# Attention scores over all 128 rows, a mask joined in thirds, and another order in V2, in a fused two-layer graph network

## What was changed

- A score tile was three matmuls over 64 rows, one head on rows 0 to 63 and the other on rows 64 to 127. It becomes two matmuls over 128 rows: `q_both` holds a head's high part on one half of the rows and its low part on the other, `twice` holds K's high (then low) part on both halves. The product low by low is now computed too. The banks' counts of readiness go by head instead of by pair.
- In F2 ScalarE and VectorE write these tiles in halves: two ops each per Q unit, four each for the first four K units. The other four K units are laid out by 32 transfers from SBUF to SBUF.
- The mask is joined by thirds of 128 queries, between the first logits; it was joined in one piece ahead of V2's splits.
- V2 runs unit by unit for six units (was four) and by tiles for the last two. The six groups of scores stand behind tiles 6, 8, 10, 12, 14, 16 of 24 (were 6, 8, 10, 12, 18, 20). V2's evictions come after the sixth softmax.
- The first two WO units are split in V2, the other two in the loop at steps 12 and 18, their low parts at 21 and 22.
- Five counts (were six) are issued alone, and in the loop two more.

```diff
-ALONE = 6
+ALONE = 5
+COUNTS_IN_HEADS = tuple(g for g in range(24) if g % 2 or g >= 20)
-SCORE_BEHIND = (6, 8, 10, 12, 18, 20)
-NARROW = 4
-WO_STEPS = (9, 12, 15, 18)
+SCORE_BEHIND = (6, 8, 10, 12, 14, 16)
+NARROW = 6
+OUTER = 6
+WO_STEPS = (12, 18)
+WO_LATE = (21, 22)
...
+            def lay_k(p):
+                for e in range(2):
+                    for low in range(2):
+                        twice, to = twice_at(p, e, low)
+                        for half in range(2):
+                            sp.dma_start(twice[rows_of(half), to].bitcast(F32),
+                                         k_part(p, low)[rows_of(e), :].bitcast(F32)).then_inc(laid[p - RING], 16)
+            sp.wait_ge(unit_done, U_V2)
+            lay_k(4)
+            lay_k(5)
+            sp.wait_ge(score_done, 2 * 4 * NT)
+            lay_k(6)
+            lay_k(7)
...
-                for _ in range(COUNTS_IN_V2[g_] if g_ < EARLY else g_ % 2):
+                for _ in range(COUNTS_IN_V2[g_] if g_ < EARLY else g_ in COUNTS_IN_HEADS):
...
             softmax(3)
+            split_unit(U_WO)
+            softmax(4)
+            split_unit(U_WO + 1)
+            softmax(5)
             take_v(0)
-            softmax(4)
             take_v(1)
-            softmax(5)
...
+            v.wait_ge(mask_loaded, 32)
+            join_mask(0)
+            logits(0)
+            join_mask(1)
+            logits(1)
+            join_mask(2)
+            sums(0)
             next_lo(U_V2 + RING)
             next_lo(U_V2 + RING + 1)
-            logits(0)
-            logits(1)
-            sums(0)
             next_lo(U_V2 + RING + 2)
...
-                for n, (l, r) in enumerate(((t2_hi, t2_hi), (t2_hi, t2_lo), (t2_lo, t2_hi))):
-                    for e in range(2):
-                        q = slice(DH * e, DH * (e + 1))
-                        last = mm(score_bank(g, e)[:, 0:N], l[q, sq], r[q, sk], start=n == 0, stop=n == 2)
-                last.then_inc(score_done, 1)
+                if t == 0 and p >= RING:
+                    pe.wait_ge(laid[p - RING], 128)
+                for e in range(2):
+                    q = (2 * p + e) * N + t * P
+                    for low in range(2):
+                        twice, k = twice_at(p, e, low)
+                        last = mm(score_bank(g, e)[:, 0:N], q_both[:, q:q + P], twice[:, k], start=low == 0, stop=low == 1)
+                    last.then_inc(score_done, 1)
...
-            for k in range(RING):
+            for k in range(OUTER):
...
-                for k in range(RING, KT):
+                for k in range(OUTER, KT):
```

More of the change, by code:

```diff
@@ L142, in build @@
         pt_lo = sb("pt_lo", 2 * NT * N, F32R, z1 + 6 * NT * N * 4)
-        o_hi = sb("o_hi", ACTS, F32R, z1b + ACTS * 4)
-        o_lo = sb("o_lo", ACTS, F32R, z1b + 2 * ACTS * 4)
+        o_at = z1b + ACTS * 4
+        o_hi = sb("o_hi", 2 * ACTS - N, F32R, o_at)
+        o_lo = sb("o_lo", 2 * ACTS - N, F32R, o_at + N * 4)
+        twice_c = sb("twice_c", ACTS, F32R, o_at)
         a_cnt = sb("a_cnt", R * NT * N, F32, z1)
@@ L161, in build @@
         keys = [sb("keys_a", KEY * P, F32, z2 + ACTS * 4), sb("keys_b", (EC - KEY) * P, F32, z2 + 3 * ACTS * 4)]
-        t2_hi = sb("t2_hi", 2 * ACTS, F32R, z2)
-        t2_lo = sb("t2_lo", 2 * ACTS, F32R, z2 + 2 * ACTS * 4)
+        q_both = sb("q_both", 2 * ACTS, F32R, z2)
+        twice_b = sb("twice_b", ACTS, F32R, z2 + 2 * ACTS * 4)
+        k_plain = sb("k_plain", ACTS, F32R, z2 + 3 * ACTS * 4)
         a_hi = sb("a_hi", R * NT * N, F32R, z2)
@@ L176, in build @@
         xt_lo = sb("xt_lo", ACTS, F32R, z3 + ACTS * 4)
+        twice_a = sb("twice_a", ACTS, F32R, z3 + ACTS * 4)
         v2_hi = sb("v2_hi", ACTS, F32R, z3)
@@ L272, in build @@
         v_ready = sem("v_ready")
+        laid = [sem(f"laid{j}") for j in range(RING)]
         score_done = sem("score_done")
@@ L382, in score_bank, with rows_of, k_part, twice_at @@
             return bank[(2 if g < NARROW or g % 2 else 0) + e]
+        def rows_of(half):
+            return slice(half * DH, (half + 1) * DH)
+        def k_part(p, low):
+            at = (2 * (p - RING) + low) * N
+            return k_plain[:, at:at + N]
+        def twice_at(p, e, low):
+            tile = (twice_a, twice_b, twice_c, twice_b)[p // 2]
+            at = (p % 2 * 4 + 2 * e + low) * N
+            return tile, slice(at, at + N)
+        def o_col(k):
+            return (k + KT // 2) % KT * 2 * N
         def logit_slot(n):
@@ L452, in _ @@
                     load(i * RING + j, j)
-            sp.wait_ge(score_done, PAIRED)
+            def lay_k(p):
[11 more added lines that the diff above has]
+            lay_k(7)
+            sp.wait_ge(score_done, 2 * PAIRED)
             sp.dma_start(x1[:, :], x_nat).then_inc(xres_loaded, 16)
@@ L704, in _, with take_half @@
                 split_next(2 * 2, j)
[L705 to L709, removed]
-                else:
[L711 to L717, removed]
+            def take_half(to, u, e):
+                return a.activation(to, bank[u % RING][rows_of(e), 0:N], ACT.Identity, bias=bias_col[rows_of(e), u:u + 1])
+            act.wait_ge(mask_placed, len(EARLY_GROUPS))
+            act.wait_ge(late_placed, len(LATE_GROUPS))
+            act.wait_ge(count_placed, len(COUNT_GROUPS))
+            for j in range(KT):
+                act.wait_ge(unit_done, U_F2 + j + 1)
+                for e in range(2):
+                    last = take_half(q_both[rows_of(e), (2 * j + e) * N:(2 * j + e + 1) * N], U_F2 + j, e)
+                last.then_inc(f_hi, 1)
+                split_next(U_F2 // RING, j)
+            for p in range(KT):
+                u = U_F2 + KT + p
+                act.wait_ge(unit_done, u + 1)
+                if p < RING:
+                    for e in range(2):
+                        twice, to = twice_at(p, e, 0)
+                        for half in range(2):
+                            last = take_half(twice[rows_of(half), to], u, e)
+                else:
+                    last = a.activation(k_part(p, 0), bank[u % RING][:, 0:N], ACT.Identity, bias=bias_col[:, u:u + 1])
+                last.then_inc(f_hi, 1)
+                split_next(2 + U_F2 // RING, p)
             def take_v(t):
@@ L744, in take_o @@
                 act.wait_ge(pv_done, 2 * NT * (p + 1))
-                a.activation(o_hi[:, p * N:(p + 1) * N], bank[7][:, 0:N], ACT.Identity,
+                a.activation(o_hi[:, o_col(p):o_col(p) + N], bank[7][:, 0:N], ACT.Identity,
                              bias=bias_col[:, 5 * KT + p:5 * KT + p + 1]).then_inc(o_hi_made, 1)
@@ L769, in _ @@
                 if g in WO_STEPS:
-                    split_unit(U_WO + WO_STEPS.index(g))
+                    split_unit(U_WO + 2 + WO_STEPS.index(g))
                 if g >= TAKE and (g - TAKE) % NT == 0:
@@ L952, in take_tile, with take_half_lo @@
                 v.wait_ge(f_hi, u + 1)
-                if u < U_F2:
-                    hi, lo = t1_hi[:, u * N:(u + 1) * N], t1_lo[:, u * N:(u + 1) * N]
-                else:
-                    hi, lo = (t2[:, (u - U_F2) * N:(u - U_F2 + 1) * N] for t2 in (t2_hi, t2_lo))
-                d.scalar_tensor_tensor(lo, bank[u % RING][:, 0:N], bias_col[:, u:u + 1], hi,
-                                       ALU.add, ALU.subtract).then_inc(f_lo, 1)
+                p = u - U_F2 - KT
+                if U_F2 <= u < U_F2 + KT:
+                    for e in range(2):
+                        s = slice((2 * (u - U_F2) + e) * N, (2 * (u - U_F2) + e + 1) * N)
+                        last = take_half_lo(q_both[rows_of(1 - e), s], u, e, q_both[rows_of(e), s])
+                elif 0 <= p < RING:
+                    for e in range(2):
+                        twice, hi = twice_at(p, e, 0)
+                        for half in range(2):
+                            last = take_half_lo(twice[rows_of(half), twice_at(p, e, 1)[1]], u, e, twice[rows_of(e), hi])
+                else:
+                    hi, lo = (t1[:, u * N:(u + 1) * N] for t1 in (t1_hi, t1_lo)) if u < U_F2 else \
+                        (k_part(p, low) for low in range(2))
+                    last = d.scalar_tensor_tensor(lo, bank[u % RING][:, 0:N], bias_col[:, u:u + 1], hi,
+                                                  ALU.add, ALU.subtract)
+                last.then_inc(f_lo, 1)
+            def take_half_lo(to, u, e, hi):
+                return d.scalar_tensor_tensor(to, bank[u % RING][rows_of(e), 0:N], bias_col[rows_of(e), u:u + 1], hi,
+                                              ALU.add, ALU.subtract)
             def find_same(row, key, to, n):
@@ L1015, in _, with join_mask @@
                     find_group(k, row, key, group, sum(c1 - c0 for _, _, _, (c0, c1), _ in finds[:i]), placed)
[L1017 to L1021, removed]
+            def join_mask(t):
+                s = slice(t * N, (t + 1) * N)
+                d.scalar_tensor_tensor(mask_kept[:, s], mask_late[:, s], ABSENT / 2, mask[:, s], ALU.is_le, ALU.mult)
```

(45 more changed lines are left out.)

## What the kernel has to compute

```python
q = x @ wq.T + bq; k = x @ wk.T + bk; v = x @ wv.T + bv              # "F1", 24 units
q2 = (q @ wiq.T + biq).reshape(N, H, D).transpose(1, 0, 2)           # "F2", 8 units
k2 = (k @ wik.T + bik).reshape(N, H, D).transpose(1, 0, 2)           # "F2", 8 units
v2 = (v @ wiv.T + biv).reshape(N, H, D).transpose(1, 0, 2)           # "V2", 8 units
mask = _build_mask(edge_index, edge_type, edge_type_weights, x.dtype)  # (N, N)
scores = jnp.einsum('hnd,hmd->hnm', q2, k2) * scale + mask[None]
attn = jax.nn.softmax(scores, axis=-1)
out = jnp.einsum('hnm,hmd->hnd', attn, v2)
out = out.transpose(1, 0, 2).reshape(N, OUT_F) @ wo.T + bo           # "WO", 8 units
# afterwards, in the second layer, per relation r:
sums = jax.ops.segment_sum(msgs * mask[:, None], dst, num_segments=n)
```

## Baseline

| what | us |
|---|---|
| median of three runs | 756.33 (754.16 to 756.34) |
| the profiled execution, its span | 757.29, 755.6 |
| TensorE busy over the span | 740.0 (98%) |
| 140.00 to 173.00 (most of F2): TensorE, VectorE, ScalarE, GpSimd busy | 33.00, 14.65, 12.24, 26.45 |
| 173.00 to 213.50 (V2): the same | 39.55, 19.82, 17.17, 21.09 |
| 213.50 to 223.40 (first steps of the loop): the same | 7.42, 7.15, 4.87, 7.61 |
| 223.40 to 240.00 (loop): the same | 16.44, 13.77, 15.31, 14.00 |
| 240.00 to 262.00 (loop): the same | 22.00, 21.24, 20.25, 17.93 |
| TensorE's scores waiting for VectorE's logits, in V2 (line 1354) | 0.9, once |
| VectorE's op of the form `o_lo` (128x384, from a bank, with a bias) | 0.608 each |
| ScalarE's op of the form `o_hi` (128x384, from a bank, with a bias) | 0.582 each |
| a split of a weight unit: ScalarE, VectorE | 1.059, 1.223 each |

### One profiled run, no edit

One profiled execution on the slowest core, in us unless ns is written; L12 is line 12 of the kernel. 1 busy time (PEld: TensorE's weight loads), 2 busy tenths in 40 slices (PEclk: granted clock), 3 DMA queues, 4 the chain that ended last, 5 costly groups with the idle time before them and its releaser, 6 DMA issues.

```text
span 755.6 us, 10540 instructions
## 1 busy us (share of the span) xinstructions
PE 740.0 (98%) x3724; PEld 642.6 (85%) x3724; DVE 391.4 (52%) x814; ACT 296.8 (39%) x469; POOL 401.3 (53%) x265
## 2 busy tenths in 40 slices
PE   9999999999989999999999999999999999999994
PEld 7999999997767788878888888888888888888883
DVE  6799994446359937792241423232232423232975
ACT  5663333434459833743233232232232332324312
POOL 2047887884568844365444544544544544445941
PEclk9999999999999999999999999999999999999998
DMA  8984455546310154934233233232232332324302
GB/s 322 416 318 134 117 140 139 139 113 182 77 1 1 16 209 112 382 121 141 84 112 111 83 111 106 88 111 99 96 111 90 104 111 87 108 83 167 112 28 84
DMA packets 36055, 97.58 MB, mean 129 GB/s; under 512 B 12150, under 2 KB 13943, under 8 KB 35510
## 3 DMA queue, kind: packets, MB, share of 16 engines
q1 hardware_dynamic: 26064, 92.42, 34.8%
q0 software_dynamic: 9616, 4.61, 4.4%
q10 hardware_dynamic: 342, 0.13, 0.1%
HBM read 89.59 MB, written 7.55 MB: 129 GB/s over the span
## 4 chain that ended last, share of the span: by engine, by line
PE 70%; DMA 10%; POOL 7%; DVE 7%; issue 4%; ACT 1%; SPq 0%; POOLq 0%; DVEq 0%; ACTq 0%
PE bank L1270 19%; PE bank L1272 18%; PE bank L1271 18%; DMA count_table<-found,place_at 7%; PE bank L1529 5%; PE bank L1526 4%; POOL count_table L552 3%; DVE junk L963 3%; DMA raw<-weights 3%; DVE w_lo L901 2%; POOL mask_table L528 2%; POOL late_table L540 2%; PE bank L1368 2%; PE bank L1292 1%; PE bank L1354 1%
## 5 line engine op out<-in xcount | busy, mean ns | idle before, releaser
L502 POOL TENSOR_TENSOR w_lo<-raw,w_hi 128x1024 fp32r<-128x1024 f32 x84 | 211.0, 2515 | 208.6 <-ACT w_hi L648 180.6
L648 ACT ACTIVATE w_hi<-raw 128x1024 fp32r<-128x1024 f32 x100 | 105.8, 1058 | 201.2 <-PE bank L1272 197.1
L1272 PE MATMUL bank<-w_hi,mean_lo 128*128 128x512 f32 x378 | 148.3, 392 | 0.0
L1271 PE MATMUL bank<-w_lo,mean_hi 128*128 128x512 f32 x378 | 148.2, 392 | 0.0
L1270 PE MATMUL bank<-w_hi,mean_hi 128*128 128x512 f32 x378 | 147.0, 389 | 0.0
L1210 DVE TENSOR_TENSOR bank<-bank,rcount 128x384 f32<-128x384 f32 x64 | 36.2, 566 | 194.0 <-PE bank L1529 193.8
L552 POOL DMA_INDIRECT count_table<-found,place_at x51 | 86.7, 1701 | 49.1 <-DMA count_table<-found,place_at 41.5
L1272 PEld LDWEIGHTS bank<-w_hi,mean_lo 128*128 128x128 f32 x378 | 70.9, 188 | 14.9
L1271 PEld LDWEIGHTS bank<-w_lo,mean_hi 128*128 128x128 f32 x378 | 70.9, 188 | 13.7
L1270 PEld LDWEIGHTS bank<-w_hi,mean_hi 128*128 128x128 f32 x378 | 71.0, 188 | 13.4
L901 DVE TENSOR_TENSOR w_lo<-raw,w_hi 128x1024 fp32r<-128x1024 f32 x51 | 62.3, 1222 | 12.4 <-ACT w_hi L648 6.5
(11 more groups left out here) (219 smaller groups left out, 1409.8 us busy)
## 6 DMA issues: line engine op xcount, KB each, us to landing
raw<-weights SPq DMA_DIRECT2D x137, 512.0 KB, 3.3
count_table<-nothing SPq DMA_DIRECT2D x8, 576.0 KB, 14.0
a_hi<-count_table SPq DMA_DIRECT2D x1, 4608.0 KB, 14.7
ahead<-weights SPq DMA_DIRECT2D x4, 512.0 KB, 11.7
keys_b<-key_row POOLq DMA_DIRECT2D x1, 1728.0 KB, 15.5
raw<-weights SPq DMA_DIRECT2D x6, 256.0 KB, 7.7
keys_a<-key_row POOLq DMA_DIRECT2D x1, 1536.0 KB, 10.8
x<-x_nat SPq DMA_DIRECT2D x1, 1536.0 KB, 6.8
```

What stands on the lines that cost most here:

```text
L502: g.tensor_tensor(w_lo[:, s], raw[:, s], w_hi[:, s], ALU.subtract).then_inc(lo_split, 1)
L648: a.activation(w_hi[:, s], raw[:, s], ACT.Copy).then_inc(hi_split, 1)
L1271: mm(dst, l_hi, r_lo, start=False, stop=False)
L1272: return mm(dst, l_lo, r_hi, start=False, stop=stop)
```

## On the chip

The kernel now needs 0.71% more time.

The changed kernel took 760.77 us (median of 12), the kernel before 756.34 us beside it: 1.0071 of it, with a 95% interval of 1.0051 to 1.0090. It is slower, by 0.5 to 0.9%. The profiled execution took 760.34 us, its span is 758.6 us (755.6 before).

A forecast was written before the change was run, and what follows sets the result against it. The prediction took TensorE, 98% busy, to bound the kernel. It summed 3.6 + 2.2 = 5.8 us off 756.3 to 750.4 us, between 746.8 and 754.2; faster by over 0.3% 0.79, within 0.3% 0.13, slower 0.08.

The forecast's parts named there:

- The score form: In the loop, a group of scores gains 0.16 us at best; fifteen groups still follow, for about 2.2 us.
- WO splits taken out of the loop: In the loop, they relieve VectorE (21.24 of 22.00 us busy) and keep TensorE from being held there; no time given.
- The wait at the fourth group's transposes: 2.47 us before a transpose awaiting GpSimd's probabilities; one count fewer brings them 3.6 us forward, TensorE 3.6 us ahead behind it.
- V2 becomes 2 us shorter: In V2, 0.9 us of waiting for first logits goes, and six score groups lose form changes, about 1.2 us.
- F2 has room: In F2, twenty more ops of 0.6 us make VectorE's 14.65 into 27 of 33 us, ScalarE's 12.24 into 24.
- The strongest way to the other side: Copies and weight loads lengthen eleven counts' transfers by 0.7 us each; probabilities 8 us later, 758 us; slower overall 0.08.
- 3.6 + 2.2 = 5.8 us off: Whole kernel: 3.6 us ahead behind the transpose's wait plus 2.2 us from the loop's score groups, off 756.3 us.

## Review

### Why the prediction was wrong

I forecast 750.4 us and faster by 0.8%; it was slower by 0.71%. The main cause of the measured outcome is the place of TensorE's code, which the prediction did not look at: with 48 matmuls fewer, the code behind a branch at 340 us shifted by 92 instructions, and TensorE stood 2.17 us nine matmuls behind the branch and then ran at half clock until 348 us, 3.8 us in all. With that code put back in place by unexecuted matmuls alone, the changed kernel fell from 1.0071 to 1.0030 of the kernel before; the kernel before, with its code moved to the changed kernel's place alone, rose to 1.0033. Either way it is some 0.3 to 0.4%, in two runs that change nothing that is executed. The rest of the miss is a gain that did not reach the end of the kernel, as the last point says.

Point by point:

- The score form (0.16 us a group, 2.2 us over the rest of the loop): right in kind and near in size, though fifteen groups at 0.16 make 2.4 and not 2.2. The loop went from 2.67 to 2.49 us a step, 2.6 us over 14 steps. About 1.0 of these is not the form: in the kernel before the weight loads of the transposes waited four times for VectorE's low parts, 1.0 us in all between 225.8 and 263 us, and not once in the same steps of the changed loop. That leaves some 1.6 us for the form, 0.12 a step, as an estimate. The Trainium skill, in "TensorEngine Tiling (Array Packing)", section "Key Properties", says that a change of tiling mode drains TensorE; the trace agrees, since the first matmul behind the scores took 0.29 us before and 0.17 after, outside the steps in which its weights wait for VectorE.
- WO splits taken out of the loop keep TensorE from being held by VectorE: right, and worth that 1.0 us, to which the sum gave no price; the four steps that were held were three steps apart, as were the four splits.
- The wait at the fourth group's transposes goes, by one count fewer ahead of it (3.6 us): its direction was right in the profiled pair, where the kernel was 2.8 us ahead behind it. But the 2.47 us was a property of one execution: another run of the same instructions, with unexecuted code added, had no wait there, and the kernel before with the counts behind the loop left out had one of 1.34 us. A term that large should not have rested on one trace.
- V2 becomes 2 us shorter: wrong. The wait for the logits grew from 0.9 to 2.18 us, because three splits (4.86 us from the first's start to the last's end) now stand on VectorE between the second and the third group's logits, where the order before had one. From its first matmul to its last V2 took 39.39 us (174.34 to 213.73) instead of 39.11 (174.21 to 213.32).
- F2 has room: right. TensorE stayed busy for all 33.00 us of 140 to 173, with VectorE at 23.25 and ScalarE at 20.32, where 27 and 24 were forecast.
- The strongest way to the other side, copies that lengthen the transfers of the early counts: it did not happen; the first probabilities were in time, and TensorE was busy for 9.85 of 9.90 us there (213.5 to 223.4 us).
- The step that failed is the sum, "3.6 + 2.2 = 5.8 us off": it carried the lead from the loop to the end of the kernel, with nothing set against it behind the loop. The lead was there, 5.36 us at the nineteenth group's transposes; 0.85 us were left of it at 326 us, and then the code behind the branch took 3.8. Two counts added to the loop's end made the last probabilities wait (3.39 us); with those two put behind the loop and the code in place the kernel took 1.0003 of the kernel before (0.9984 to 1.0022), because the norm then waited for the counts instead (2.64 us, and half clock behind it). With the counts behind the last probabilities left out of both kernels, the changed one took 752.51 us and the kernel before 757.27: a gain of 4.8 us, which a chain of serial transfers on GpSimd had held. That this is near the forecast of 5.8 is in part luck: the forecast had V2 2 us shorter, which it was not, and its 3.6 us rest on a wait that in two other traces of the kernel before was 1.34 us and nothing.

The intervals allow the split between code place and counts to be a few tenths of a per cent either way: moving the two counts behind the loop took off 1.7 us, with overlapping intervals, and the kernel before itself took 756.34, 754.46 and 756.26 us beside these runs. That the counts hold the gain rests on the pair of kernels without the last counts, whose intervals stand apart (0.9929 to 0.9973 against 0.9982 to 1.0025).

### What to carry to other kernels

A gain on the busiest engine is worth what the next chain lets through: before summing, follow the serial chain of the other engine (here one transfer after another on GpSimd, whose end the norm awaits) to where the two meet, and see how much room it leaves there. When a change alters how many instructions stand ahead of a branch, look for waits put down to "issue" just behind the branch's target, and test for them by adding code that never runs. A wait that is to be removed should be seen in more than one execution.

### What the runs showed of the hardware

- The wait put down to "issue" follows the place of the code. Counting two instructions a matmul, it came 18 and 20 instructions behind the branch's target with the target at places 180 and 179 of 256, and not with it at 15 or 16. The profile counts 18 packets and 0.29 MB on the instruction queue q8 of the changed kernel, that is 16 KB each. The Trainium skill, in "Runtime: NRT & Kernel Launch", section "Instruction fetch mechanics", says that code is refilled in blocks of 16 KiB (256 instructions) and that a taken branch out of the window must wait for its block; the size agrees, but here the first nine and ten matmuls behind the target ran without a wait. The Trainium skill says in the same section that the cost of crossing a block is "mostly hidden": behind this branch it was not, at 2.17 and 1.88 us. In both traces that stall, a 16 KB transfer of this queue was under way as the wait began (from 342.19 us for 1.11 us, and from 339.67 for 0.93), and TensorE went on 1.4 and 1.5 us after its end; in the changed kernel with its code put back one ran from 341.66 for 1.03 us and nothing waited. That the next block of code was not yet there is argued from this and from the place of the code: no row says for which engine a transfer is, and by the count the stall stands at 198 or 199 and not at a multiple of 256, which stays open.
- A standstill of TensorE was followed by some 3 us at half clock (granted clock 0.50) after 2.17, 1.88, 2.96 and 2.64 us of idle time, but not after the 3.39 us at 274.65 in the changed kernel, nor after 2.47 us in the kernel before. So a wait of one size can cost its own length or over half as much again.
- Counts sent one by one were 3.28 us apart when little else moved (0 GB/s from 295.07 to 298.35 us); beside the loads of the residual and of four weight units one transfer took 8.77 us.
